# A two-layer mixture kernel: new order of its steps, second-layer recurrence steps allowed behind the experts, a product in PSUM, two gathers in another place

**Profiler page.** One profiled execution on the slowest core, in us unless ns is written; L12 is line 12 of the kernel. 1 busy time (PEld: TensorE's weight loads), 2 busy tenths in 40 slices (PEclk: granted clock), 3 DMA queues, 4 the chain that ended last, 5 costly groups with the idle time before them and its releaser, 6 DMA issues.

```text
span 170.9 us, 2457 instructions
## 1 busy us (share of the span) xinstructions
PE 150.2 (88%) x768; PEld 130.3 (76%) x768; DVE 131.9 (77%) x283; ACT 79.6 (47%) x185; POOL 103.6 (61%) x110
## 2 busy tenths in 40 slices
PE   0099999999995985997997999999999969999991
PEld 0078888988894864885996899998988858878880
DVE  0999979999999979844888947899699354695434
ACT  3899870736163024203428855772823201325640
POOL 5557595897667787799061966647340777762130
PEclk9999999999999999999999999999999999999999
DMA  4999999997013013129700263022033233342111
GB/s 129 241 356 357 400 408 299 204 217 283 18 42 113 33 40 112 69 69 338 278 3 2 77 180 131 2 77 77 14 113 107 61 106 107 93 106 84 61 61 61
DMA packets 14844, 23.63 MB, mean 138 GB/s; under 512 B 1974, under 2 KB 10375, under 8 KB 14704
## 3 DMA queue, kind: packets, MB, share of 16 engines
q1 hardware_dynamic: 13152, 19.48, 36.6%
q0 software_dynamic: 1536, 3.99, 7.4%
q10 hardware_dynamic: 144, 0.00, 0.0%
HBM read 15.29 MB, written 8.39 MB: 139 GB/s over the span
## 4 chain that ended last, share of the span: by engine, by line
DVE 45%; PE 34%; issue 8%; POOL 5%; DMA 4%; ACT 3%; DVEq 0%; SPq 0%; POOLq 0%; ACTq 0%
PE hb L1007 15%; PE dn L1007 14%; DVE cond_s L778 5%; DVE nf L726 5%; DVE df L726 4%; DVE df L733 3%; DVE nf L733 2%; DVE rden L784 2%; PE dk L1007 2%; DVE hid L843 2%; DMA wu_s<-wu 2%; POOL buf L497 2%; DVE hidm L843 2%; DVE bufT L851 2%; DVE cond_s L776 1%
## 5 line engine op out<-in xcount | busy, mean ns | idle before, releaser
L1007 PE MATMUL hb<-xc,sup_s 128*128 128x256 f32 x136 | 30.7, 380 | 0.0
L1007 PEld LDWEIGHTS hb<-xc,sup_s 128*128 128x128 f32 x136 | 25.5, 190 | 3.3
L1007 PE MATMUL hb<-bufT,mup_w 128*112 128x320 f32 (+1 forms) x144 | 24.2, 318 | 1.6 <-DVE hidm L843 1.3
L590 ACT ACTIVATE gate_a<-hb 128x256 f32<-128x256 f32 (+3 forms) x38 | 15.2, 402 | 22.0 <-PE hb L1007 21.2
L1007 PEld LDWEIGHTS hb<-bufT,mup_w 128*112 128x112 f32 (+1 forms) x144 | 21.3, 179 | 3.4 <-DVE hidm L843 2.0
L1007 PE MATMUL dn<-mdn_s,hidm 112*128 112x256 f32 x96 | 22.1, 380 | 0.0
L1007 PE MATMUL dn<-sdn_s,hid 128*128 128x256 f32 x96 | 21.9, 383 | 0.1
L1007 PEld LDWEIGHTS dn<-sdn_s,hid 128*128 128x128 f32 x96 | 17.8, 190 | 2.9 <-DVE hid L843 0.7
L544 ACT ACTIVATE gd<-df,gain 128x255 f32<-128x255 f32 x16 | 8.1, 508 | 24.8 <-DVE df L726 24.3
L417 POOL DMA_INDIRECT slots_in<-htok,put_at x16 | 16.2, 1015 | 5.4 <-issue 4.8
L1007 PEld LDWEIGHTS dn<-mdn_s,hidm 112*128 112x128 f32 x96 | 17.7, 190 | 2.4 <-issue 0.3
(11 more groups left out here) (137 smaller groups left out, 306.7 us busy)
## 6 DMA issues: line engine op xcount, KB each, us to landing
mup_s<-mup SPq DMA_DIRECT2D x4, 704.0 KB, 15.6
slots_in<-outb SPq DMA_DIRECT2D x10, 256.0 KB, 10.0
slots_out<-outb SPq DMA_DIRECT2D x8, 256.0 KB, 2.1
buf<-slots_in SPq DMA_DIRECT2D x4, 384.0 KB, 4.6
k<-k_cm SPq DMA_DIRECT2D x4, 256.0 KB, 4.1
xc<-x_cm SPq DMA_DIRECT2D x4, 256.0 KB, 7.4
sup_s<-sup SPq DMA_DIRECT2D x2, 512.0 KB, 7.7
xt<-x_tm SPq DMA_DIRECT2D x1, 1024.0 KB, 10.9
```

Of the source, the lines that this page charges most:

```text
L590: nc.scalar.activation(dst, src, ACT.Silu).then_inc(silu_ready, 1)
L1007: return nc.tensor.matmul(dst, w, m, start=first, stop=last)
```

**Timings so far.**

- profiled execution's own time: 172.7 us
- span of its trace: 170.9 us
- PE busy: 150.2 us (88%)
- VectorE (DVE) busy: 131.9 us (77%)
- ScalarE (ACT) busy: 79.6 us (47%)
- GpSimd (POOL) busy: 103.6 us (61%)
- granted TensorE clock: 1.0 throughout
- DVE busy in 0 to 20, 20 to 40, 40 to 60 us: 15.3, 18.5, 19.5 us
- PE busy in 80 to 100, 100 to 120, 120 to 136 us: 18.0, 19.9, 16.0 us

**Task.**

```
def _bi_wkv(r, k, v, w, u, time_emb):
    ...
    ek = exp(min(k, 30)); ekv = ek * v; euk = exp(min(u + k, 30))
    nf, df = forward scans of (ekv, ek);  nb, db = backward scans     # a = a * decay + x_t
    num = nf + nb - ekv + euk * v
    den = df + db - ek + euk
    return sigmoid(r) * (num / maximum(den, 1e-8)) * (0.8 + 0.2 * tf)

# layer 0: 8 experts with 320 slots each, top 2 of 8 per token, and a shared MLP of width 704
x = x + ffn0(bi_wkv(x, k, k, w0, u0, cond))
# layer 1: relu MLP and one expert matrix, weighted by the sum of the two routing weights
x = x + ffn1(bi_wkv(x, k, k, w1, u1, cond))
```

**Patch.** The tables get new values; one more shared chunk (SPLIT) stands ahead of the experts. The list of steps reaches past the last chunk (only two steps, of the last sequence, stand behind the experts: 4 at chunk 38, 5 at chunk 39). The product of the two denominators (`pair`) moves from SBUF to the upper half of the PSUM bank that holds the decay. The gathers of the third and fourth sequence land in the experts' up weights instead of ekv, and the second layer's scaled expert rows in gate_a instead of nf. Which engine does the first layer's division (H0_ON_VECTOR) and the floor (MAX_ON_VECTOR) changes for some sequences.

```
-SPLIT = 1
-EARLY_AT = 4
-EARLY = 5
-FILL = {3: 19, 8: 1, 9: 2}
+SPLIT = 2
+EARLY_AT = 1
+EARLY = 7
+FILL = {3: 16, 11: 2}
 AHEAD = 5
-HIGH_AT = (9, 12)
-HOLD = (1, 3, 6)
-SILU_FIRST = (0, 1, 3, 5, 6, 7, 8, 10, 12)
-TURN_AT = (3, 12, 14)
-ROUTE_AT = (6, 12, 14)
-RANK_AT = (11, 12, 14)
-PLACE_AT = (9, 12, 14)
-FETCH_AT = 32
+HIGH_AT = (5, 7)
+HOLD = (1, 2, 3, 4, 5)
+SILU_FIRST = (1, 4, 10, 12, 15, 16)
+TURN_AT = (3, 10, 15)
+ROUTE_AT = (3, 10, 15)
+RANK_AT = (6, 14, 16)
+PLACE_AT = (6, 14, 15)
+FETCH_AT = 35
-STEPS0 = (5, 0, 4, 0, 0, 0, 0, 1, 0, 2, 1, 2, 1, 2, 0, 0, 0, 0, 0)
-STEPS1 = (0, 0, 0, 0, 0, 0, 0, 0, 0, 0, 0, 0, 0, 1, 1, 0, 2, 0, 0, 1, 0, 0, 4, 1, 0, 0, 2, 1, 2, 1, 1, 0, 3, 0, 0)
-DOWN_BEHIND = (11, 12, 18)
-TAKE_BEHIND = (14, 17, 18)
-GATE_AT = (1, 8)
-SPREAD = {2: 0, 10: 3, 11: 3, 15: 8}
-H0_ON_VECTOR = (0, 3)
+STEPS0 = (5, 3, 0, 0, 0, 0, 1, 1, 0, 2, 2, 1, 1, 0, 2, 0, 0, 0, 0)
+STEPS1 = (0, 0, 0, 0, 0, 0, 0, 0, 0, 0, 0, 0, 0, 0, 0, 1, 0, 0, 2, 1, 1, 0, 1, 0, 4, 0, 2, 0, 2, 0, 2, 0, 2, 0, 3, 1, 0, 0, 1, 1, 0, 0, 0, 0)
+DOWN_BEHIND = (9, 14, 19)
+TAKE_BEHIND = (16, 18, 19)
+GATE_AT = (3, 13)
+SPREAD = {0: 0, 9: 2, 10: 3, 13: 7, 15: 8}
+H0_ON_VECTOR = (2,)
 Q1_ON_VECTOR = (0, 3)
-PADS_AT = (1, 1, 1, 5, 5, 5)
-MAX_ON_VECTOR = (1, 3, 4, 6, 7)
+PADS_AT = (1, 5, 5, 5, 5, 5)
+MAX_ON_VECTOR = (1, 2, 3, 4, 5)
...
-        pair = cond_s[:].rearrange("p b s -> p (b s)")
+        pair = hb[3][:, T:2 * T]
...
-        got2 = ekv[:].rearrange("p b c t -> p (b c t)").rearrange("p (k n d) -> p k n d", k=2, n=TB * 2)
+        got2 = mup_s[:].rearrange("p e c m -> p (e c m)")[:, 0:2 * TB * 2 * C].rearrange("p (k n d) -> p k n d", k=2, n=TB * 2)
...
-        for c in range(nlate + 1):
+        for c in range(nchunks + B):
...
-            if c == nlate:
+            if c == nchunks + B - 1:
                 n0, n1 = len(steps0), len(steps1)
...
                 if b == 2:
-                    pool.wait_ge(q1_ready, B)
+                    pool.wait_ge(up_ready, nlate)
...
-                    nc.gpsimd.tensor_tensor(xt[:, n], nf[:, i], xt[:, n], ALU.add).then_inc(ex_added, 1)
+                    nc.gpsimd.tensor_tensor(xt[:, n], gate_a[:, i, 0:C], xt[:, n], ALU.add).then_inc(ex_added, 1)
+
+            gather(0)
+            for c in range(nlate + 1, nchunks):
+                behind_steps(c)
+            gather(1)
+            behind_steps(nchunks)
+            gather(2)
+            behind_steps(nchunks + 1)
+            gather(3)
+            add_expert(1)
+            behind_steps(nchunks + 2)
+            add_expert(2)
+            behind_steps(nchunks + 3)
...
-            for l, b, step in plan[nlate]:
-                wkv(l, b, step)
             for c in range(nlate, nchunks):
+                for l, b, step in plan[c]:
+                    wkv(l, b, step)
                 hidden(c)
...
                 v.wait_ge(tanh1_done, b + 1)
+                v.wait_ge(q1_ready, b + 1)
```

More of the change, by code:

```diff
@@ L491, in _, with gather @@
             pool.wait_ge(routed, 1)
-            for b in range(B):
+            def gather(b):
                 if b == 2:
-                    pool.wait_ge(q1_ready, B)
+                    pool.wait_ge(up_ready, nlate)
                 for i in range(TB):
@@ L499, in _, with add_expert @@
                             in_offset=bass.IndirectOffsetOnAxis(ap=get_at[:, j, b * TB + i:b * TB + i + 1], axis=0)).then_inc(gathered[b], 16)
-            for b in range(1, B - 1):
+            def add_expert(b):
                 for i in range(TB):
@@ L655, in _ @@
                     take_out(e - 1)
-            scales(nlate)
             for c in range(nlate, nchunks):
+                scales(c)
                 silu(c)
@@ L668, in _ @@
             for b in range(B):
+                scales(nchunks + b)
                 act.wait_ge(up1_ready, b + 1)
@@ L689, in _ @@
                             act.wait_ge(ex_added, (b - 2) * TB + i + 1)
-                        nc.scalar.activation(nf[:, i], hb[2 + i][:, 0:C], ACT.Copy, scale=rw[:, b, 2, i:i + 1]).then_inc(ex_taken, 1)
+                        nc.scalar.activation(gate_a[:, i, 0:C], hb[2 + i][:, 0:C], ACT.Copy, scale=rw[:, b, 2, i:i + 1]).then_inc(ex_taken, 1)
         @block.vector
@@ L775, in wkv @@
                         v.wait_ge(den_floored, len([m for m in range(1, n + 1) if m not in MAX_ON_VECTOR]))
-                    nc.vector.tensor_tensor(pair[:], eu[:, 0], eu[:, 1], ALU.mult).then_inc(paired, 1)
+                    nc.vector.tensor_tensor(pair, eu[:, 0], eu[:, 1], ALU.mult).then_inc(paired, 1)
                     v.wait_ge(paired, n)
-                    after(tick(nc.vector.reciprocal(pair[:], pair[:])))
+                    after(tick(nc.vector.reciprocal(pair, pair)))
                 else:
@@ L783, in wkv @@
                         v.wait_ge(q1_ready, n - B)
-                    nc.vector.tensor_tensor(rden[:], pair[:].unsqueeze(1).to_broadcast([P, CH, T]), eu[:, ::-1], ALU.mult).then_inc(rden_ready, 1)
+                    nc.vector.tensor_tensor(rden[:], pair.unsqueeze(1).to_broadcast([P, CH, T]), eu[:, ::-1], ALU.mult).then_inc(rden_ready, 1)
                     if l == 0 and b in H0_ON_VECTOR:
@@ L969, in _ @@
             for b in range(B):
+                for l, b_, step in plan[nchunks + b]:
+                    wkv(l, b_, step)
                 if b + 1 < B:
```

**After the run.** Run time went down by 1.4%.

The changed kernel took 171.05 us (median of 10 runs, 170.05 to 173.37) against 172.86 us before (median of 10): a ratio of 0.9857, 95% interval 0.9812 to 0.9903, so 1.4% faster. Some executions of either kernel come out over 1.5% longer than its fastest, and the ratios leave those out. The profiled execution took 171.68 us with a span of 169.9 us, longer than most of the others; its trace therefore shows 1.0 us of gain (170.9 to 169.9) where the medians differ by 1.8 and the ratio stands for some 2.5 (1.43% of 172.9).

What follows compares the result with a forecast made beforehand. VectorE was taken to bound the kernel to 62.0 us, then PE level with GpSimd's scatters, then PE in the experts and last layer. 172.9 - 1.2 (earlier experts) - 1.0 (other collisions) gave about 170.7 us, range 167.0 to 173.4.

Steps and rivals of the forecast that it cites:

- The experts are bound by PE: Experts and last layer: PE was taken as the bound, after VectorE up to 62.0 us and PE level with GpSimd's scatters.
- a further 1 us from other collisions: Whole kernel: 1 us less from other collisions of VectorE with GpSimd that the new order may avoid.
- The experts start 1.2 us earlier: Start of the experts: 1.2 us earlier, as the scatters end at about 72.5 us instead of 73.72.
- fourth hidden values: First layer, fourth batch element: its hidden values, at 62.0 us before, come some 2 us earlier.
- scatters ended: GpSimd ahead of the experts: ten scatters of 1.28 us each behind its product end at about 72.5 us, before 73.72.
- placement and last multiply: VectorE before 62.0 us: second ranking's placement moved behind that point, 2.7 us less; pair product's last multiply 0.8 us less.
- PE and the scatters ran level: From the fourth hidden values (62.0 us) to the experts: PE and GpSimd's scatters run about level.
- One shared chunk more ahead of the experts costs nothing: PE ahead of the experts: one more shared chunk (1.7 us) fits within the 1.2 us earlier start.
- Behind the experts nothing is won: Behind the experts: first gather starts at 132.69 us; a chunk less only lengthens PE's wait, so no gain.
- PE's wait for the first gathered rows: Behind the experts: PE's 1.23 us wait gets longer, and the deferred reciprocal and multiply fall into it.
- one multiply from 1.49 to about 0.7 us: VectorE, pair product in PSUM: its last multiply has one SBUF operand less and could shorten by 0.8 us.

**Why the prediction was right, and where its sum was not.**

The time was forecast at 170.7 us and measured at 171.05. It was right, but the terms of its sum were not: the experts gave more than it allowed, a fall of TensorE's clock that it did not have took three quarters of that back, and the earlier start gave half of what was forecast. That the sum came within 0.4 us is in part luck.

**The main cause** is the order of VectorE's work inside the experts. Before, up to four recurrence steps stood between the two products (SiLU times up) of one expert, and PE waited for the second (1.2 us the longest) or took longer over a group of matmuls (3.36 us against 2.98). The change puts the steps between experts: from the second expert's first matmul to the next shared chunk behind the experts, PE took 43.86 us before and 41.82 after. With only these steps put back, the changed kernel took 175.27 us, slower than the kernel before (ratio 1.0118 against 0.9857), and this stretch 45.57. The kernel before with the new places of the steps, the pair product in PSUM and the later fetch of the gathers' indices had the whole gain: 171.17 us (0.9825), and 41.79 in this stretch. With the new places alone it had none (174.32 and 173.94 us): a multiply 1.1 us too long and the fetch's 2.3 us stood ahead of the last expert's products. Which of the other two lines the places need was not tried apart. But the changed kernel with the pair back in SBUF kept 42.07 us in this stretch, so beside the rest of the change the experts do not need the PSUM.

**"The experts are bound by PE", and "a further 1 us from other collisions" of VectorE with GpSimd.** This term was mis-sized, and for the most part it looked in the wrong place. PE was busy in the experts, but it waited and its groups were stretched: the stage took 47.78 us before and takes 45.30 with the change at full clock (in the run with idle products), so 2.5 us were there, not 1. What cost them was in the main VectorE's own steps ahead of a product. The prediction did not follow which step stood ahead of which product in the experts.

**"The experts start 1.2 us earlier".** The steps up to it came as forecast: fourth hidden values 2.1 us earlier (59.9 against 62.0; forecast 2), scatters ended at 72.65 us (forecast 72.5), placement and last multiply without their stalls. But the experts' first matmul came only 0.64 us earlier (80.43 against 81.07), and it ran slow. The loads of the slots went out 1.07 us earlier (73.99 against 75.06 us), but PE, which before went from its shared chunks into the transposes without a wait, had now finished them and waited 1.80 us for the slots. The granted clock then fell to 0.50, the 1.2 GHz level, and the first expert's 18 matmuls took 4.73 us instead of 2.85. With seven idle products (of the identity, used by nothing) in that wait the clock stayed at 1.0 and the span was 167.6 us instead of 169.9. Taking VectorE's long operation away alone (5.24 us to 0.56) did not keep the clock, which leaves PE's wait as the reason. In that trace the experts began at 80.06 us, 1.0 earlier than before, so some 0.4 us of the missing start may be this operation's doing; with the idle products, where it was short too but PE had them to do, they began at 80.28, so this is not shown. The prediction saw that PE and the scatters ran level, but not that being early costs PE its clock. The page "TensorE: Matmul & The Clock Gate" of the Trainium skill, section "What's actually happening", says that the gate follows how busy the array has been; the windows agree (0.50 after the wait, 1.00 with the idle products).

**"One shared chunk more ahead of the experts costs nothing".** Borne out as far as the trace shows: PE waited 1.80 us for the slots with this chunk done. It was not undone by itself.

**"Behind the experts nothing is won".** Right: that part took 42.05 us before, 42.29 after, and 42.02 to 42.26 in four of the other traces; in the two others a lower clock lengthened it (last section). PE's wait for the first gathered rows grew from 1.23 to 2.08 us, as said.

The sum, from the traces: start -0.64 (forecast -1.2), experts at full clock -2.48 (47.78 to 45.30; forecast -1.0 for all collisions), lower clock +1.88 (47.18 less 45.30; not in the forecast), behind +0.24 (forecast 0): together -1.00 us, the difference of the spans (170.9 to 169.9). Other executions lost less to the clock: those of 170.05 to 170.94 us had a mean granted clock of about 0.99, the profiled one 0.98.

**The pair in PSUM.** The forecast of one multiply from 1.49 to about 0.7 us was right (0.69); all seven together take 4.8 us, and 8.0 with the pair in SBUF. With the pair put back to SBUF the changed kernel took 173.28 us (0.9974), nearly all of the gain lost: in its trace the experts started 1.04 us later (81.47 against 80.43), and the lower clock took more, in the first expert and behind the experts. The page "SBUF — State Buffer" of the Trainium skill, section "SBUF: two separate sides", states that a VectorE operation with two SBUF inputs and a GpSimd operation that reads SBUF exclude each other for a whole instruction; these two sums agree, since with one input in PSUM the multiply kept 0.69 us beside a GpSimd product (57.28 to 58.55 us).

**What to carry to other kernels.**

Where a helper engine does long side work between the products that feed TensorE, count not only its busy time: put the side work between the groups that TensorE needs together, and look for stretched matmul groups, not only for listed waits. An engine that gets to a wait earlier wins only if what it waits for moves too; here a wait of some 2 us on TensorE cost another 1.9 at the lower clock, and seven idle products in it took 2.3 us off the span. An intermediate that VectorE alone uses was worth keeping in PSUM while GpSimd worked in SBUF beside it (4.8 us against 8.0).

**What the runs showed of the hardware.**

One VectorE operation on 128x512 elements (the cap) lasted 5.24 us: it started 0.4 us ahead of three GpSimd operations that followed one another from 72.65 to 77.20 us, and ended just behind them. In the changed kernel with the steps back at their old places, and with the pair back in SBUF, it again started 0.4 us ahead of them, and took 5.22 us both times. Where it started 0.72 us ahead (at 72.05 us, GpSimd's first at 72.77, in the run with idle products) it took 0.39 us. So one such operation can be held through several GpSimd operations, and a few tenths of a us in its start went with whether it was.

The wait behind the experts can also cost the clock: in the profiled executions with the pair in SBUF and with the cap moved ahead, PE waited 2.1 us for the gathered rows, and the 12 matmuls behind took 4.00 and 4.34 us instead of 2.75, at a granted clock of 0.50. The changed kernel's own trace has the same wait (2.08 us) without this fall, and with the steps at their old places it was 2.45 us, again without. Nor did a wait of 1.84 us at 66.80 us cost the kernel before its clock, while one of 1.80 us at the same step did so in the kernel before with the new places, the pair in PSUM and the later fetch. When the clock falls and when not stays open; the kernel before, too, had runs with a mean granted clock of 0.99.
